# A selective scan's u = silu(x) made by one ScalarE function between two table loads, and the scan's product with C split in two

### Which function is being tuned?

```python
u = silu(conv(x_part) + conv_b)                       # 384 channels x 274 tokens
for each direction k:                                 # forward, backward
    delta = softplus(dt @ dtw_k.T + dtb_k)
    # for each of the 16 states n:
    h[t] = h[t-1] * exp(delta[t] * A_n) + delta[t] * u[t] * B_n[t]
    y[t] += h[t] * C_n[t]
    y += u * D_k
out = (y_0 + flip(y_1)) * z @ out_proj.T
```

### Which lines change?

u is made by one ScalarE instruction with the function Silu, straight into its buffer, at unit 6 of the batch before. Silu is in another table than exp and ln, so a table load comes before it and another before the next exponential. The four sigmoid passes and GpSimd's product are gone. In the 22 units of a batch whose product VectorE does, the scan is two instructions (blocks 0 and 1, then block 2) and so is the product, in the order scan, scan, product, product; each product waits for its own scan. The diff, cut to its core:

```diff
         ND = NS - NP
         RING = 4
         RINGP = 2
+        JA = J - 1
         HALVES = [(0, 512), (512, J * L)]
         SLOTS = 8
         AHEAD = 4
...
         X_LAST, O_LAST, S_LAST, E_LAST = nth("x", 2), nth("o", 2), nth("s", 1), nth("e", 1)
         BC, Z_LAST, T_LAST = nth("bc", 0), nth("z", 2), nth("t", 1)
         AHEAD_OF = {"s": -2, "l": -2, "o": -1, "z": 0, "x": 1, "dt": 1, "bc": 1, "p": 1, "e": 2, "t": 2}
-        SG_AT, SILU_AT, GATE_AT, DELTA0_AT, DELTA1_AT = (6, 9, 10, 11), 13, 0, 24, 0
+        SILU_AT, GATE_AT, DELTA0_AT, DELTA1_AT = 6, 0, 24, 0
         SOFT_AT = {20: (0, 0), 21: (0, 1), 29: (1, 0), 30: (1, 1)}
         LN_AT = {4: (0, 1), 14: (1, 4), 15: (4, 6), 20: (6, 7), 23: (7, 10), 24: (10, 11), 26: (11, 13)}
         LN_OPS = 13
...
                     gp.wait_ge(dbu_ok, UN * (i - 1) + NS * k + NS)
                 gp.tensor_tensor(du[:, k, :, :], delta[:, k, :, :], u_s[:, :, :], ALU.mult).then_inc(du_ok, 1)
 
-            def times_sigmoid(i):
-
-                gp.wait_ge(sg_ok, i + 1)
-                if not is_first(i):
-                    gp.wait_ge(skip_ok, i)
-                    gp.wait_ge(du_ok, 2 * i)
-                gp.tensor_tensor(u_s[:, :, :], relx[:, :, :], absx[:, :, :], ALU.mult).then_inc(u_ok, 1)
-
             def times_b(i, u):
 
                 k, n = u // NS, u % NS
...
                 for u in range(UN):
                     if u == DELTA1_AT:
                         delta_du(i, 1)
-                    if u == SILU_AT and not is_last(i):
-                        times_sigmoid(i + 1)
                     if u == DELTA0_AT and not is_last(i):
                         delta_du(i + 1, 0)
                     if u % 2 == 0 and is_unit(i, u + AHEAD):
...
                     act.wait_ge(sp_exp, c + 4)
                     act.activation(absx[:, :, :], absx[:, :, :], ACT.Ln, bias=1.0).then_inc(sp_ln, 1)
 
-            def sigmoid(b, step, x_last):
-
-                c = 3 * b
-                if step == 0:
-                    act.wait_ge(misc_free, x_last + 1)
-                    act.activation(absx[:, :, :], relx[:, :, :], ACT.Relu, bias=c_sat[:, :]).then_inc(sg_exp, 1)
-                elif step == 1:
-                    act.wait_ge(sg_exp, c + 1)
-                    act.activation(absx[:, :, :], absx[:, :, :], ACT.Exp, scale=-1.0, bias=c_sat[:, :]).then_inc(sg_exp, 1)
-                elif step == 2:
-                    act.wait_ge(sg_exp, c + 2)
-                    act.activation(absx[:, :, :], absx[:, :, :], ACT.Ln, bias=1.0).then_inc(sg_exp, 1)
-                else:
-                    act.wait_ge(sg_exp, c + 3)
-                    act.activation(absx[:, :, :], absx[:, :, :], ACT.Exp, scale=-1.0).then_inc(sg_ok, 1)
+            def silu(b, x_last):
+
+                act.wait_ge(misc_free, x_last + 1)
+                if not is_first(b):
+                    act.wait_ge(skip_ok, b)
+                    act.wait_ge(du_ok, 2 * b)
+                act.activation(u_s[:, :, :], relx[:, :, :], ACT.Silu).then_inc(u_ok, 1)
 
             def exps(i, u):
 
...
                     for n, kind, j, k in uses_at(i, u - 1):
                         b = AHEAD_OF[kind]
                         take(number(i, n), bank(i, n, p), kind, j, k, i + b, (p + b) % 2)
-                    if u in SG_AT and has(i, "x"):
-                        sigmoid(i + 1, SG_AT.index(u), number(i, X_LAST))
+                    if u == SILU_AT and has(i, "x"):
+                        silu(i + 1, number(i, X_LAST))
                     if u in SOFT_AT and has(i, "x"):
                         soft(i + 1, *SOFT_AT[u])
                     if u in LN2_AT and has(i, "o"):
...
                     exps(0, 0)
                 take(c, c % 2, kind, j, k, b, b)
                 if kind == "x" and j == 2:
-                    for step in range(4):
-                        sigmoid(0, step, c)
+                    silu(0, c)
                 if kind == "p" and j == 2:
                     soft(0, k, 0)
                     soft(0, k, 1)
...
                 k = u // NS
                 dve.wait_ge(dbu_ok, UN * i + u + 1)
                 dve.wait_ge(da_ok, UN * i + u + 1)
-                a = da_ps[:, u % 2, 0:J * LP]
                 b = dbu_s[:, u % SLOTS, :, :].rearrange("p j t -> p (j t)")
-                o = b if on_pool(u) else a
-                if k == 1:
-                    a, b, o = a[:, ::-1], b[:, ::-1], o[:, ::-1]
-                dve.tensor_tensor_scan(o, a, b, 0.0, ALU.mult, ALU.add).then_inc(scan_ok, 1)
+                if on_pool(u):
+                    parts = [(0, J * LP, scan_ok)]
+                else:
+                    parts = [(0, LP * JA, part_ok), (LP * JA, J * LP, scan_ok)]
+                for lo, hi, signal in parts:
+                    x, y = da_ps[:, u % 2, lo:hi], b[:, lo:hi]
+                    o = y if on_pool(u) else x
+                    if k == 1:
+                        x, y, o = x[:, ::-1], y[:, ::-1], o[:, ::-1]
+                    dve.tensor_tensor_scan(o, x, y, 0.0, ALU.mult, ALU.add).then_inc(signal, 1)
 
             def times_c(i, u, p):
                 k, n = u // NS, u % NS
...
                 m = dve_units(0, u)
                 if not (is_first(i) and m < RING):
                     dve.wait_ge(hc_free, dve_units(i, u) - RING + 1)
+                h = da_ps[:, u % 2, 0:J * LP].rearrange("p (j t) -> p j t", j=J)[:, :, 1:LP]
+                o = hc[:, (m + 2 * ND * p) % RING, :].rearrange("p (j t) -> p j t", j=J)
+                dve.wait_ge(part_ok, dve_units(i, u) + 1)
+                dve.tensor_tensor(o[:, 0:JA, :], h[:, 0:JA, :], c_all[k][:, n:n + 1, :].to_broadcast([128, JA, L]), ALU.mult)
                 dve.wait_ge(scan_ok, UN * i + u + 1)
-                h = da_ps[:, u % 2, 0:J * LP].rearrange("p (j t) -> p j t", j=J)[:, :, 1:LP]
-                dve.tensor_tensor(hc[:, (m + 2 * ND * p) % RING, :].rearrange("p (j t) -> p j t", j=J), h, c_all[k][:, n:n + 1, :].to_broadcast([128, J, L]), ALU.mult)\
+                dve.tensor_tensor(o[:, JA:J, :], h[:, JA:J, :], c_all[k][:, n:n + 1, :].to_broadcast([128, J - JA, L]), ALU.mult)\
                    .then_inc(hc_full, 1)
 
             def body(i, p, g):
```

More of the change, by code:

```diff
@@ L92, in early_fusion_kernel @@
         c_eps = sb(s2c, "c_eps", [R0, 1])
-        c_sat = sb(s2c, "c_sat", [128, 1])
         s0 = ExitStack()
@@ L216, in early_fusion_kernel @@
         misc_free = sem("misc_free")
-        sg_exp = sem("sg_exp")
-        sg_ok = sem("sg_ok")
         u_ok = sem("u_ok")
@@ L229, in early_fusion_kernel @@
         scan_ok = sem("scan_ok")
+        part_ok = sem("part_ok")
         hc_full = sem("hc_full")
@@ L579, in body @@
                         times_c(i, u - 1)
-            times_sigmoid(0)
             delta_du(0, 0)
@@ L626, in _ @@
             act.preload_act_table_set("natural_log_exp_and_others")
-            act.wait_ge(clear1, 6)
+            act.wait_ge(clear1, 5)
             def take(count, bk, kind, j, k, b, p):
@@ L1075, in _ @@
             dve.memset(c_eps[:, :], EPS).then_inc(clear1, 1)
-            dve.memset(c_sat[:, :], 43.0).then_inc(clear1, 1)
             dve.memset(lst2[:, :, :], 0.0).then_inc(clear1, 1)
```

### What does the profiler show before the change?

One profiled execution on the slowest core, in us unless ns is written; L12 is line 12 of the kernel. 1 busy time (PEld: TensorE's weight loads), 2 busy tenths in 40 slices (PEclk: granted clock), 3 DMA queues, 4 the chain that ended last, 5 costly groups with the idle time before them and its releaser, 6 DMA issues. The chain is left out here.

```text
span 3146.5 us, 45987 instructions
## 1 busy us (share of the span) xinstructions
PE 2872.2 (91%) x12380; PEld 1883.9 (60%) x12380; DVE 2738.5 (87%) x2083; ACT 2343.6 (74%) x5870; POOL 2726.7 (87%) x1172
## 2 busy tenths in 40 slices
PE   6899999999999999999999999999999987579998
PEld 4555555555555555555555555555555554369998
DVE  3999999999999999999999999999999999843332
ACT  5778887877777787777877888787777776465554
POOL 4999999999999999999999999999999999324443
PEclk8999999999999999999999999999999999879999
DMA  5333333333333333333333333333333333412221
GB/s 187 126 112 126 136 135 122 119 134 135 122 113 118 129 135 124 135 135 135 132 126 119 126 135 135 122 119 134 135 123 113 111 116 124 131 42 66 66 68 51
DMA packets 72419, 375.45 MB, mean 119 GB/s; under 512 B 17738, under 2 KB 42884, under 8 KB 55492
## 3 DMA queue, kind: packets, MB, share of 16 engines
q1 hardware_dynamic: 63748, 351.30, 31.9%
q0 software_dynamic: 8512, 22.46, 2.5%
HBM read 343.01 MB, written 30.71 MB: 119 GB/s over the span
## 5 line engine op out<-in xcount | busy, mean ns | idle before, releaser
L553 POOL TENSOR_TENSOR dbu_s<-rows_bc,du 128x1644 f32<-128x1644 f32 x512 | 1729.6, 3389 | 35.0 <-POOL hp L565 22.6
L775 ACT ACTIVATE da_ps<-delta,a_neg 128x274 f32<-128x274 f32 x3072 | 1343.4, 479 | 444.6 <-DVE hc L1127 366.7
L1116 DVE TENSOR_TENSOR_SCAN da_ps<-da_ps,dbu_s 128x825 f32<-128x825 f32 x704 | 1313.5, 1866 | 36.2 <-POOL dbu_s L553 36.1
L963 PE MATMUL y_ps<-hc,ident 128*128 128x512 f32 (+1 forms) x2816 | 1138.1, 528 | 111.8 <-DVE hc L1127 111.2
L963 PEld LDWEIGHTS y_ps<-hc,ident 128*128 128x128 f32 x2816 | 511.8, 192 | 595.1 <-issue 380.4
L1127 DVE TENSOR_TENSOR hc<-da_ps,rows_bc 128x822 f32<-128x822 f32 x704 | 713.6, 1014 | 75.0 <-DVE da_ps L1116 2.8
L565 POOL TENSOR_TENSOR hp<-dbu_s,rows_bc 128x822 f32<-128x822 f32 x320 | 569.9, 1781 | 49.3 <-DVE dbu_s L1116 49.0
L1116 DVE TENSOR_TENSOR_SCAN dbu_s<-da_ps,dbu_s 128x825 f32<-128x825 f32 x320 | 596.8, 1865 | 0.0
L958 PE MATMUL y_ps<-hp,ident 128*128 128x512 f32 (+1 forms) x1280 | 494.6, 508 | 3.7 <-POOL hp L565 3.6
L958 PEld LDWEIGHTS y_ps<-hp,ident 128*128 128x128 f32 x1280 | 242.3, 190 | 205.6 <-issue 154.2
L904 PE MATMUL misc<-hx,inT 96*128 96x274 f32 x1152 | 287.1, 400 | 3.2 <-ACT hx L652 1.7
(11 more groups left out here) (152 smaller groups left out, 2968.6 us busy)
## 6 DMA issues: line engine op xcount, KB each, us to landing
rows_bc<-bc_rows SPq DMA_DIRECT2D x128, 2192.0 KB, 8.9
xt<-in_patches SPq DMA_DIRECT2D x32, 591.0 KB, 3.8
h<-h_s SPq DMA_DIRECT2D x32, 222.8 KB
xh<-h SPq DMA_DIRECT2D x32, 222.8 KB
rows<-xh SPq DMA_DIRECT2D x32, 148.5 KB
rows<-xh SPq DMA_DIRECT2D x32, 147.0 KB
rows_bc<-in_w_head SPq DMA_DIRECT2D x1, 4096.0 KB, 12.3
rows<-xh SPq DMA_DIRECT2D x32, 115.5 KB
```

The source lines that it names most:

```text
L553: gp.tensor_tensor(dbu_s[:, s:s + 2, :, 1:LP], b_all[k][:, n:n + 2, :].unsqueeze(2).to_broadcast([128, 2, J, L]), du[:, k, :, :].unsqueeze ...
L775: e = act.activation(da_ps[:, u % 2, LP * j + 1:LP * j + LP], delta[:, k, j, :], ACT.Exp, scale=a_neg[:, J * k + j, n:n + 1])
L963: mm = pe.matmul(y_ps[:, a:b], ident[:, :], hc[:, (dve_units(0, u) + 2 * ND * p) % RING, a:b], start=False, stop=last)
L1116: dve.tensor_tensor_scan(o, a, b, 0.0, ALU.mult, ALU.add).then_inc(scan_ok, 1)
```

### How fast was the old version?

| what | value |
|---|---|
| time, median of 3 runs | 3149.04 us (3148.68 to 3149.35) |
| profiled execution | 3148.23 us, its span 3146.5 us |
| busy, of the span: TensorE / VectorE / ScalarE / GpSimd | 2872.2 / 2738.5 / 2343.6 / 2726.7 us |
| busy in the stretch 400 to 2400 us: the same four | 1878.6 / 1936.2 / 1590.7 / 1937.4 us |
| a batch in that stretch | about 83 us |
| waits of scans for GpSimd, for ScalarE | one, 36.1 us, at the start; none |
| waits of exponentials for VectorE's product, scan | 366.7 us, 73.8 us |

### What was expected?

The prediction took VectorE to bound the middle of the kernel, its scans and products following without a gap. Its terms summed as 3149 - 35 + 71 = about 3187 us, range 3145 to 3235, with a 0.76 chance of slower.

### Did it help?

The kernel now needs 8.7% more time.

The changed kernel takes 3423.14 us (3421.0 to 3423.48) against 3149.19 us: 1.087 times the time before (95% interval 1.085 to 1.089), 274 us slower. A batch in the middle of the scans takes 92.1 us in place of 83. That it would be slower was forecast, that it would be so much slower was not.

A forecast was written before the change was run, and what follows sets the result against it.

The forecast's parts named there:

- two table loads of 1.28 us in a batch: On ScalarE, right after unit 7's exponentials: two loads of 1.28 us and one pass of about 0.97 us without a break.
- The price of the pair: At unit 8, VectorE waits about 2.3 us for exponentials behind load, Silu, load, in each of 31 batches: 71 us lost.
- The split: VectorE's scans and products: 0.19 us of waiting saved, 0.14 us for two added instructions; net 0.05 us for 704 units, 35 us.
- GpSimd isn't the limit: In the scan stage, GpSimd loses a product of 1.93 us per batch, but this was given no gain in time.
- The sum: Whole kernel: 3149 us less 35 gained by four instructions plus 71 lost to the Silu's loads, about 3187 us.

### Why was the prediction wrong?

**The main cause: ten table loads a batch where two were counted.** This is the step that failed. The prediction took the change for what it sets out to do, two table loads of 1.28 us in a batch: one ahead of the Silu, one ahead of the next exponential. But these loads are placed automatically. Once the Silu's table has replaced the one with which the kernel starts, a load stands ahead of the next Exp, of the next Ln and of the Exp behind it again, so the table chosen for Exp can't be one that serves Ln too, nor the other way round. The batches have two Lns in the softplus and one in each of two norms, between exponentials: 1 + 4 loads away and as many back. The trace of the changed kernel shows 64 loads ahead of the softplus's Ln, 32 and 30 ahead of the norms', 32 ahead of the Silu and 155 ahead of the exponentials, 1.283 us each, where the kernel before had one load ahead of its batches. With one line more, which loads the table that holds exp and ln together right behind the Silu, two loads are left in a batch and the time falls from 3423.1 to 3172.6 us. So 250.6 us come from the eight others. The rest is small: 72.4 us for the pair around the Silu, less the 49 us that the remainder of the change gains; 250.6 + 72.4 - 49 = 274 us, the measured loss.

The Trainium skill, page ScalarE: Activation LUTs, section Table sets: the hidden batching unit, says that such tables hold a named set of functions, that ln followed by exp costs one load with the set natural_log_exp_and_others, which has both, and that a pass of the compiler puts a load ahead of each activation that needs one. The trace agrees with the last: the changed kernel has 318 loads, of which its code asks for one by name. With one load for ln and exp together it agrees only where the kernel asks for that set by name; left alone, ln and exp cost a load each, and the measurement decides.

**The price of the pair: right.** A batch is 32 units, one for each direction and state. The prediction said: load, Silu pass, load hold ScalarE right behind the exponentials of unit 7, a short unit, so that VectorE waits about 2.3 us at unit 8 in each of 31 batches, 71 us. The Silu between two loads, without the split of scan and product, measured 3222.5 us against 3150.1: 72.4 us, and VectorE waited 2.4 us for exponentials 29 times. With Relu in place of Silu, and so no load, the kernel with the split fell from 3172.6 (two loads) to 3100.2 us, again 72.4.

**The split: the right total by luck, out of two errors.** The prediction gave 35 us, from a saved wait of 0.19 us a unit less two fixed costs of 0.07. The kernel before with the split and nothing else measured 3112.2 us, 38 less. A unit with its product in fact went from 2.91 to 2.81 us (2.905 to 2.799 in the mean), since an added instruction cost 0.05 us and not 0.07: the two scans take 1.83 us to the start of the first product, where one scan takes 1.78 to the start of an independent one, and the two products take 0.98 us to the next scan against 0.93. That is 704 x 0.105 = 74 us. A pause of some 2.2 us at the first scan behind each of the 12 jumps back of the loop over batches took up to 27 of it. The kernel before has no such pause, and the prediction had no term for it. The remaining 9 us aren't accounted for one by one.

**GpSimd isn't the limit: nearly.** The prediction gave nothing for the product that GpSimd loses. That product left with no gain where the scans were not split (the 72.4 us above are the pair's full price). With the split, VectorE's work had shrunk, and a kernel without the product, without the four ScalarE passes and without loads took 3100.2 us against 3112.2. Which of these gave the 12 us is not separated.

**The sum, had there been two loads.** The parts as measured give 3149 - 38 + 72 = 3183 us, against a forecast of 3187 us; with two loads and the split together the kernel measured 3172.6. So the model of the stage held for the pair, and for the split its total held by luck. The count of the loads that the edit causes did not, and with ten of them the time was 188 us above the top of the range.

**Why the eight loads hurt so much.** The changed kernel's trace has 318 loads, that of the kernel with two a batch 66: 252 x 1.283 = 323 us more of ScalarE, which in the latter is idle a quarter of its span. On average it had room, but each load stands ahead of a small or medium pass and the one back stands ahead of exponentials that VectorE needs within one unit of 1.8 to 2.8 us, as only two PSUM banks hold them. A 0.30 us Ln became a block of 2.9 us, and VectorE stalled 1.6 us behind it. Scans waited for exponentials 334 us in all, against none before. Not all of it is ScalarE held by its own loads: in one kind of place TensorE, left waiting by a held ScalarE, came back at half its clock, and ScalarE and then VectorE waited for it (the last section has its rows). And since the scans wait, the split is worth nothing: without the split, Silu and ten loads took 3411.3 us, the changed kernel 3423.1.

### What carries over to other kernels?

Count what an edit adds in the compiled program, not in the source: one function of another table in a loop can undo a table that was loaded once by name, for every Exp and Ln of the loop. Where exp and ln alternate, load their common table by name right behind the stranger; better still keep the stranger out, as here even the two loads (72 us) cost more than four passes and a product that were nobody's bottleneck. The split of a dependent pair is worth keeping by itself, 38 us here, but look at the first instruction behind each jump of a loop that it lengthens.

### What did the hardware show beyond this?

A load and what stands next to it follow each other with about 0.02 us between them: load, Silu, load took from 1501.18 to 1504.68, 3.50 us, for 2 x 1.283 + 0.89. The Trainium skill, ScalarE: Activation LUTs, section What ACT_TABLE_LOAD costs, gives 1283 ns for the load, which is also the mean in the trace, and a drain on top, 2.66 us for a switch. By that figure the two switches alone would be 5.3 us, an estimate; the two loads and the pass between them took 3.50 us, this trace has no such drain, and the measurement decides.

The loop over batches had no price before, and 2.2 us at each jump back once VectorE's part of a turn had grown by 44 or 88 short instructions; instruction packets rose from 112 to 174 with it. They come in a burst at the pause: with the split and without loads, five packets moved between 1523 and 1529 us, where VectorE stood idle until 1527.89 us; around the same jump of the kernel before, between 1549 and 1555 us, it was two. The Trainium skill, page Runtime: NRT & Kernel Launch, section Instruction fetch mechanics, says that a taken branch whose target isn't in the current window of instructions has to fetch it first. The packets agree with that; no run here shows the fetch itself ending the wait.

TensorE's clock carried the delay of a table load on. Rows of the changed kernel, where the load ahead of a norm's Ln had held ScalarE, and with it the input of TensorE's next product (L912, of the softplus):

```profile
1483.62 1.28 PE L912 MATMUL misc<-dt_in,dtT_s 48*128 48x274 f32 x2 [3.26 <-ACT dt_in L646]
1484.82 3.11 PE L942 MATMUL y_ps<-hc,ident 128*128 128x512 f32 x4
1491.31 0.49 ACT L657 ACTIVATE absx<-misc,dtb 128x274 f32<-128x274 f32 x1 [3.90 <-PE misc L912]
1493.48 1.88 DVE L1099 TENSOR_TENSOR_SCAN dbu_s<-da_ps,dbu_s 128x825 f32<-128x825 f32 x1 [2.67 <-ACT da_ps L755]
```

TensorE had stood idle for 3.26 us, and the granted clock from 1484 to 1490 us was 0.50, the lower of its two levels (1.2 of 2.4 GHz); from 1477 to 1483 us it was 1.00. Four products that take 1.65 us at the full clock took 3.11 us. ScalarE then waited 3.90 us for the next product of the softplus and VectorE 2.67 us for the exponentials behind it, more than behind the Silu's pair. At this unit of the batch (unit 20) VectorE waited 75 us in all in the changed kernel and 22 us in the one with ten loads and no split, where the granted clock from 400 to 2400 us was 0.98 and not 0.95. These 53 us are most of the 85 us by which scans waited longer in the first (334 against 249 us), which is likely why the second, though it lacks the split, is 12 us faster. Why the clock stays low for longer with the split no run here separates.
